# Attention in halves, operands in PSUM, small parts last and a new order in a fused attention and expert kernel

## The chip, the cores and the metric

The kernel runs on the 8 cores of one Trainium2 chip. Each core computes 512 of the 4096 tokens with its own copy of the weights; the cores don't talk to each other. The metric is the device time of the slowest core in microseconds. Lower is better.

## What is computed

Attention here is across the 16 heads of each token, so a token needs no other token. Then come a residual, a second normalisation, a router that picks 2 of 4 expert groups and 4 of 16 experts, and a feed-forward sum over a shared expert (352 rows) and all 16 experts (176 rows each), where experts that were not picked are weighted by zero.

```python
x = x + attn(layernorm(x))          # scores = einsum('bshd,bsHd->bshH', q, k) / sqrt(16); softmax; @ W_out + b_out
xn = layernorm(x)
scores = sigmoid(xn @ gate_w.T)     # combine: weights of the 4 picked of 16, else 0
g = silu(einsum('td,eid->tei', xn, W1)) * einsum('td,eid->tei', xn, W3) * combine[:, :, None]
y = einsum('tei,edi->td', g, W2)
z = silu(xn @ Ws1.T) * (xn @ Ws3.T) @ Ws2.T
x = x + y + z
```

## The kernel before

A core holds four tiles (TILES) of 128 tokens and 256 features. All weights of the core are loaded once, in 43 pieces of mostly 512 columns, and kept. A product in full precision is made of three cheaper ones (`product`, L794): each operand is split into a large part (hi, rounded) and a small part (lo, the rest), and hi x hi, hi x lo and lo x hi are added up in PSUM. So each weight piece must be split: ScalarE copies it to `w_hi` (`split_piece`, L227), then GpSimd (L407), or for the pieces in LO_ON_VECTOR VectorE (L459), subtracts to get `w_lo`. TensorE counts finished pieces in `wait_split`. GpSimd has also the power in each normalisation (`inverse_deviation`) and the bias (`add_bias`).

For each tile t the attention is a chain: normalise (`statistics`, `moments`, `variance`, `normalised` with norm 0), transpose on TensorE, split (`n1_hi`, `n1_lo`), queries and keys in one product of 512 columns, values in one of 256, copies out (`queries_keys_out`, `values_out`), 32 x 32 transpositions on VectorE (`qk_transposed`, `v_transposed`), scores of groups of tokens as small matmuls (`dots`), `maximum`, `shift`, `score_transposed`, exponential (`softmax_exp`), product with the values (`attended`), division (`divided`), transposition and output product (`att_transposed`, `projection`), `residual` into `xs`, and the second normalisation (norm 1) into `xm`, which is transposed into `xt`. The router's product goes into a part of the bank `pa`; `routing` is 15 small steps on VectorE that end in `comb`, the weights of the experts.

The feed-forward has TICKS = 28 steps k: four tiles by seven groups of rows (GROUP_ROWS: five of 512, one of 384, one of 224). In each, `up(k, 0)` fills the bank h1, `up(k, 1)` the bank h3, ScalarE does `silu(k)` from h1, VectorE `gated(k)` multiplies with h3 and the weights, TensorE transposes (`g_transposed`), ScalarE and VectorE split the result (`g_split`, `g_rest`), and `down(k)` adds 12 products (fewer in the small groups) to y. `finish(t)` adds y to `xs`, which is stored.

Each engine runs a list written out by hand, in order; a step that waits holds all that stand behind it on its engine. `filler` products on TensorE (L821) compute nothing of use. Line numbers in the rows of the trace are those printed here; h stands for h1 and h3.

## Time and profile before

| | before |
|---|---|
| median of 3 runs (lowest to highest) | 203.65 us (188.83 to 204.18) |
| profiled execution: its time | 190.49 us |
| its span, slowest core (all cores) | 188.7 us (184.4 to 188.7) |
| busy: TensorE, VectorE, ScalarE, GpSimd | 171.2, 113.3, 79.3, 59.4 us |
| chain that ended last: TensorE, VectorE, issue, ScalarE | 72%, 17%, 5%, 4% |
| weights: bytes read from memory | 11.49 MB, in the first 42 us |

Times in a trace count from the start of the span. PE is TensorE's matmuls, PEld its weight loads, DVE is VectorE, ACT ScalarE, POOL GpSimd. PEclk is the clock that TensorE was granted, as a share of 2.4 GHz. The chain that ended last is followed back from the last instruction, each time to what released it.

### The profile page before, as it was taken

The page shows a single profiled execution, that of the slowest core. Times are in us where ns is not written, and L with a number is a line of the kernel's source. Part 1 is how long each engine was busy: PE and PEld are TensorE (multiplying, and loading weights), DVE is VectorE, ACT ScalarE, POOL GpSimd, SP SyncE. Part 2 cuts the span into 40 slices and gives each one's busy share as a digit, 9 for nine tenths or more (in the row PEclk, how much of TensorE's full clock was granted, in tenths as well). Part 3 has the DMA queues.
Part 4 walks back from the last instruction along what each step waited for, and adds up shares of the span by engine and source line. Part 5 has one row for each costly group of instructions (what it writes and reads, how often), then busy time and mean ns, then how long its engine had stood idle before and what let it go on. Part 6 is the DMA issues. An engine that isn't in the chain of part 4 may idle for free.

```text
span 188.7 us, 3379 instructions; the slowest of 8 cores (184.4 to 188.7 us)
## 1 busy us (share of the span) xinstructions
PE 171.2 (91%) x1298; PEld 139.2 (74%) x1298; DVE 113.3 (60%) x302; ACT 79.3 (42%) x145; POOL 59.4 (31%) x64
## 2 busy tenths in 40 slices
PE   6879997898599996999999999999979998999992
PEld 3356555585586985998888899788958887888891
DVE  6469479979979699744656945265653323333441
ACT  0755787886177532213255284123442213222210
POOL 6357779999419999001000000001000000000000
PEclk9996999999789999999999999999999999999999
DMA  5999999930000000000000000000000000000000
GB/s 106 255 336 315 322 329 327 315 142 3 0 0 0 3 0 0 0 3 2 28 3 0 0 3 0 0 28 3 0 0 2 3 2 4 24 0 3 0 0 28
DMA packets 4784, 12.22 MB, mean 65 GB/s; under 512 B 640, under 2 KB 1920, under 8 KB 4768
## 3 DMA queue, kind: packets, MB, share of 16 engines
q1 hardware_dynamic: 4720, 11.88, 20.3%
q8 instruction: 10, 0.16, 0.3%
q0 software_dynamic: 48, 0.13, 0.2%
q14 instruction: 6, 0.05, 0.1%
HBM read 11.49 MB, written 0.52 MB: 64 GB/s over the span
## 4 chain that ended last, share of the span: by engine, by line
PE 72%; DVE 17%; issue 5%; ACT 4%; POOL 0%; DVEq 0%; POOLq 0%; ACTq 0%
PE h L798 30%; PE y L937 18%; PE h L821 7%; PE gps L920 6%; PE scores L798 3%; DVE work L524 3%; PE scores L851 2%; DVE g_lo L639 2%; DVE gsel L596 1%; PE pa L798 1%; DVE epick L598 1%; DVE g L631 1%; ACT g_hi L292 1%; PE ops L872 1%; PE pa L809 1%
## 5 line engine op out<-in xcount | busy, mean ns | idle before, releaser
L798 PE MATMUL h<-w_hi,xt 128*128 128x512 f32 (+2 forms) x224 | 66.4, 386 | 2.3 <-ACT g L285 2.3
L407 POOL TENSOR_TENSOR w_lo<-loaded,w_hi 128x512 fp32r<-128x512 f32 (+3 forms) x40 | 48.3, 1246 | 5.3 <-ACT w_hi L227 5.3
L798 PEld LDWEIGHTS h<-w_hi,xt 128*128 128x128 f32 x224 | 37.6, 191 | 9.3 <-ACT g L285 4.8
L292 ACT ACTIVATE g_hi<-gps 128x512 fp32r<-128x512 f32 (+2 forms) x28 | 15.5, 552 | 60.2 <-PE gps L920 60.2
L639 DVE TENSOR_TENSOR g_lo<-gps,g_hi 128x512 fp32r<-128x512 f32 (+2 forms) x28 | 17.7, 630 | 31.7 <-ACT g_hi L292 31.7
L798 PE MATMUL h<-w_lo,xt 128*128 128x512 f32 (+2 forms) x112 | 32.5, 371 | 0.0
L631 DVE SCALAR_TENSOR_TENSOR g<-g,comb,h 128x176 f32<-128x176 f32 (+6 forms) x88 | 25.1, 341 | 10.0 <-ACT g L285 8.0
L937 PE MATMUL y<-w_hi,g_hi 128*128 128x256 f32 (+1 forms) x100 | 28.9, 289 | 2.0 <-DVE g_lo L639 1.9
L937 PE MATMUL y<-w_lo,g_hi 128*128 128x256 f32 (+1 forms) x100 | 28.1, 281 | 0.0
L937 PE MATMUL y<-w_hi,g_lo 128*128 128x256 f32 (+1 forms) x100 | 28.0, 280 | 0.0
L285 ACT ACTIVATE g<-h 128x512 f32<-128x512 f32 (+2 forms) x28 | 15.3, 546 | 20.8 <-PE gps L920 20.6
L227 ACT ACTIVATE w_hi<-loaded 128x512 fp32r<-128x512 f32 (+3 forms) x43 | 23.4, 605 | 0.2
L413 POOL TENSOR_TENSOR rstd<-var,neg_half 128x1 f32<-128x1 f32 x8 | 4.4, 552 | 60.2 <-DVE var L494 60.2
L798 PEld LDWEIGHTS h<-w_lo,xt 128*128 128x128 f32 x112 | 20.6, 191 | 3.5
L937 PEld LDWEIGHTS y<-w_hi,g_hi 128*128 128x128 f32 (+1 forms) x100 | 18.8, 188 | 5.0 <-DVE g_lo L639 3.6
L821 PE MATMUL h<-ident 128*128 128x512 f32 x34 | 19.0, 690 | 1.6 <-POOL ident L425 1.6
L937 PEld LDWEIGHTS y<-w_lo,g_hi 128*128 128x128 f32 (+1 forms) x100 | 18.8, 188 | 0.7
L937 PEld LDWEIGHTS y<-w_hi,g_lo 128*128 128x128 f32 (+1 forms) x100 | 18.9, 189 | 0.0
L920 PE MATMUL gps<-ident,g 128*128 128x128 f32 (+1 forms) x100 | 16.0, 279 | 1.6 <-DVE g L631 1.6
L920 PEld LDWEIGHTS gps<-ident,g 128*128 128x128 f32 (+1 forms) x100 | 12.0, 143 | 2.3 <-DVE g L631 1.7
L821 PEld LDWEIGHTS h<-ident 128*128 128x128 f32 x34 | 7.0, 228 | 7.8 <-issue 6.2
L798 PE MATMUL scores<-w_hi,nt 128*128 128x512 f32 (+1 forms) x32 | 8.3, 353 | 1.4 <-DVE work L542 0.7
(95 smaller groups left out, 178.4 us busy)
## 6 DMA issues: line engine op xcount, KB each, us to landing
loaded<-weights SPq DMA_DIRECT2D x18, 512.0 KB, 16.0
loaded<-weights SPq DMA_DIRECT2D x4, 256.0 KB, 5.6
out<-xs SPq DMA_DIRECT2D x4, 128.0 KB, 1.7
xs<-x SPq DMA_DIRECT2D x1, 384.0 KB, 7.7
loaded<-weights SPq DMA_DIRECT2D x1, 192.0 KB, 16.0
xs<-x SPq DMA_DIRECT2D x1, 128.0 KB, 3.0
bias<-b_out POOLq DMA_DIRECT2D x1, 128.0 KB, 5.9
loaded<-weights SPq DMA_DIRECT2D x1, 128.0 KB, 18.8
```

The costliest lines, as they stand in the source:

```text
L227: copy(w_hi[:, piece_cols(k)], unsplit(k), ACT.Copy).then_inc(piece_hi, 1)
L285: copy(g[:, :n], h1[:, :n], ACT.Silu).then_inc(silu_done, 1)
L292: copy(g_hi[:r, :n], gps[:r, :n], ACT.Copy).then_inc(ghi_done, 1)
L407: tt(w_lo[:, piece_cols(k)], unsplit(k), w_hi[:, piece_cols(k)].bitcast(F32), ALU.subtract).then_inc(piece_lo_p, 1)
L413: tt(rstd[:, i:i + 1], var[:, i:i + 1], neg_half[:], ALU.pow).then_inc(n_rstd[norm], 1)
L524: vec.transpose(qkvt[:, s].rearrange("p t h -> p h t"), qkv[:, s]).then_inc(qkt_done, 1)
L631: last = vec.scalar_tensor_tensor(g[:, c0:c1], g[:, c0:c1], comb[t][:, e:e + 1], h3[:, c0:c1], ALU.mult, ALU.mult)
L639: vec.tensor_tensor(g_lo[:r, :n], gps[:r, :n], g_hi[:r, :n].bitcast(F32), ALU.subtract).then_inc(glo_done, 1)
L798: last = mm(to, left(lp, k), right(rp, k), start=(n == 0 and k == 0), stop=(n == 2 and k == KD - 1))
L821: mm(h1[:], ident[:], ident[:, None, :].broadcast_to([P, 4, P]), start=True, stop=True)
L920: last = nc.tensor.transpose(gps[:r, j * P:(j + 1) * P], g[:, j * r:(j + 1) * r], ident[:])
L937: last = mm(y[:, :D], gp[:r, rows], wp[:r, w], start=(grp == 0 and j == 0 and m == 0), stop=(grp == GROUPS - 1 and j == c - 1 and m == 2), ...
```

## The change

Queries and keys become two products of 256 columns (`qk(t, s)`, into two banks), each with its own copy (`qk_out`) and transposition. The softmax goes in halves: `score_transposed(t, h)`, `softmax_exp(t, h)`, `attended(t, h)`. `divided` becomes three steps, and its result `ao` shares the buffer of `xm` and no longer that of `xn`. The router's scores `sig`, the chosen ones `wsel` and the reciprocals `rden` lie in PSUM; the routing loses one step (`gsel`), 14 are left. The residual is added in PSUM, the second normalisation reads it there, and ScalarE copies it to `xs` (`x1_out`). In `product` and `down` the products that need the small part of the activations come last, with a wait of their own, and in tile 0 also those that need `w_lo`. VectorE takes 12 pieces for 3, GpSimd 31 for 40. There are 9 fillers of half the width for 17. `exp_next`, an exponential of one column into an unused tile, is called once, after silu(20). All five engines' lists are in a new order, and routing and division are spread between other steps.

```diff
-LO_ON_VECTOR = {0, 2, 8}
+LO_ON_VECTOR = {0, 1, 20, 22, 24, 30, 31, 34, 38, 39, 40, 41}
...
-        xn_all = sb("xn", [P, 2 * D])
-        xn, ao = [xn_all[:, i * D:(i + 1) * D] for i in range(2)], xn_all[:].rearrange("p (h d) -> p h d", d=PAD)
-        xm = [sb(f"xm{i}", [P, D]) for i in range(2)]
+        xn = [sb(f"xn{i}", [P, D]) for i in range(2)]
+        xm_all = sb("xm", [P, 2 * D])
+        xm, ao = xm_all[:, :D], xm_all[:].rearrange("p (h d) -> p h d", d=PAD)
...
-        qk_bank, v_bank = scores[:, :BANK], scores[:, BANK:]
+        qk_ps_at = [scores[:, :D], scores[:, BANK:BANK + D]]
+        v_ps_at = scores[:, D:BANK]
...
+        sig, wsel, rden = pa[:, D:D + E], pa[:, D + E:D + 2 * E], ops[:, :HEADS]
...
-            def softmax_exp(t):
-                act.wait_ge(scoret_done, t + 1)
-                copy(scoret[:], scoret[:], ACT.Exp, scale=float(HD) ** -0.5).then_inc(exp_done, 1)
+            def softmax_exp(t, h):
+                act.wait_ge(scoret_done, 2 * t + h + 1)
+                half = scoret[:, h * BANK:h * BANK + BANK]
+                copy(half, half, ACT.Exp, scale=float(HD) ** -0.5).then_inc(exp_done, 1)
+            def exp_next():
+                copy(idle[:], ident[:, :1], ACT.Exp)
+            def x1_out(t):
+                act.wait_ge(n_stats[1], t + 1)
+                copy(xs[t], pa[:, :D], ACT.Copy).then_inc(x1_out_done, 1)
...
             inverse_deviation(0, 0)
-            split_piece(1)
+            split_piece(2, 3)
             add_bias(0)
...
+            split_piece(6, 7, 8, 9, 10, 11)
+            inverse_deviation(1, 0)
+            split_piece(12, 13, 14)
+            add_bias(1)
+            split_piece(15, 16, 17, 18, 19, 21, 23, 25, 26, 27, 28, 29)
+            inverse_deviation(1, 1)
+            split_piece(32, 33, 35, 36, 37, 42)
...
             def residual(t):
-                vec.tensor_tensor(xs[t], pa[:, :D], xs[t], ALU.add).then_inc(x1_done, 1)
+                vec.tensor_tensor(pa[:, :D], pa[:, :D], xs[t], ALU.add).then_inc(x1_done, 1)
...
                     elif n == 6:
-                        vec.tensor_scalar(gsel[:], left[:, 0:4], -2.0, None, ALU.is_lt).then_inc(route, 1)
-                    elif n == 7:
-                        vec.tensor_tensor(epick[:, 0:E].rearrange("p (g e) -> p g e", g=4), by_group,
-                                          gsel[:, :, None].broadcast_to([P, 4, 4]), ALU.mult).then_inc(route, 1)
+                        vec.scalar_tensor_tensor(epick[:, 0:E].rearrange("p (g e) -> p g e", g=4),
+                                                 left[:, 0:4, None].broadcast_to([P, 4, 4]), -2.0, by_group,
+                                                 ALU.is_lt, ALU.mult).then_inc(route, 1)
...
-                        vec.tensor_tensor(comb[t][:], wsel[:], wden[:].broadcast_to([P, E]), ALU.mult).then_inc(comb_done, 1)
+                        vec.tensor_scalar(comb[t][:], wsel, wden[:], None, ALU.mult).then_inc(comb_done, 1)
...
+                pair(0, 0, start=True)
+                if pieces:
+                    if lo:
+                        pe.wait_ge(lo, count)
+                    pair(1, 0)
+                    wait_split(pe, pieces)
+                    return pair(0, 1, stop=True)
+                pair(0, 1)
+                if lo:
+                    pe.wait_ge(lo, count)
+                return pair(1, 0, stop=True)
...
-                    mm(h1[:], ident[:], ident[:, None, :].broadcast_to([P, 4, P]), start=True, stop=True)
+                    mm(h1[:, :D], ident[:], ident[:, None, :].broadcast_to([P, 2, P]), start=True, stop=True)
...
-                at_least(pe, ao_done, t)
+                at_least(pe, att_done, t)
...
-                at_least(pe, gate_exp, t)
+                at_least(pe, comb_done, t)
...
+                pe.wait_ge(ghi_done, k + 1)
...
+                for j in range(c):
+                    onto(g_hi, w_hi, j, start=(grp == 0 and j == 0))
+                    onto(g_hi, w_lo, j)
                 pe.wait_ge(glo_done, k + 1)
                 for j in range(c):
+                    last = onto(g_lo, w_hi, j, stop=(grp == GROUPS - 1 and j == c - 1))
```

What this does on VectorE shows first behind tile 0's scores. Before, from the first `normalised` of later tiles (xn) to the division (att):

```order
L501 TENSOR_SCALAR xn<-xs,mv,rstd 128x256 x2
L494 TENSOR_SCALAR var<-mv 128x1
L506 TENSOR_TENSOR nt<-pa,nt 128x256
L501 TENSOR_SCALAR xn<-xs,mv,rstd 128x256
L459 TENSOR_TENSOR w_lo<-loaded,w_hi 128x512
L506 TENSOR_TENSOR nt<-pa,nt 128x256
L555 STREAM_TRANSPOSE xn<-ops 128x512
L557 RECIPROCAL rden<-xn 128x16
L561 TENSOR_TENSOR att<-xn,rden 128x256
L506 TENSOR_TENSOR nt<-pa,nt 128x256
L524 STREAM_TRANSPOSE work<-work 128x16x32 x2
```

After, from the shift of tile 0 (work<-scores,top) to the same division:

```order
L578 TENSOR_TENSOR work<-scores,top 128x1024
L543 TENSOR_TENSOR nt<-pa,nt 128x256
L585 STREAM_TRANSPOSE work<-work 128x512
L538 TENSOR_SCALAR xn<-xs,mv,rstd 128x256 x2
L585 STREAM_TRANSPOSE work<-work 128x512
L560 STREAM_TRANSPOSE work<-work 128x16x32
L543 TENSOR_TENSOR nt<-pa,nt 128x256
L560 STREAM_TRANSPOSE work<-work 128x16x32
L592 STREAM_TRANSPOSE xm<-ops 128x512
L543 TENSOR_TENSOR nt<-pa,nt 128x256
L595 RECIPROCAL ops<-xm 128x16
L600 TENSOR_TENSOR att<-xm,ops 128x256
```

The statistics of tiles 1 to 3 now stand ahead of the shift; the transposition of tile 0's scores comes in two halves with normalisations between them, tile 1's queries and keys are transposed before tile 0's division, and the weight piece is gone from here.

The second place is tile 0's routing on VectorE. Before, from the masking of the best groups (left) to the sum of the chosen scores (wden):

```order
L594 MATCH_REPLACE left<-best,gpick 128x10
L596 TENSOR_SCALAR gsel<-left 128x4
L598 TENSOR_TENSOR epick<-sig,gsel 128x16
L602 MEMSET hold 128x1
L603 MAX best<-epick 128x8
L605 MEMSET best 128x4
L607 MEMSET hold 128x1
L608 MATCH_REPLACE left<-best,epick 128x20
L610 SCALAR_TENSOR_TENSOR wsel<-left,sig 128x16
L612 TENSOR_REDUCE wden<-wsel 128x1
L614 RECIPROCAL wden<-wden 128x1
```

After, from the same step:

```order
L634 MATCH_REPLACE left<-best,gpick 128x10
L573 TENSOR_REDUCE top<-scores 128x16
L636 SCALAR_TENSOR_TENSOR epick<-left,pa 128x16
L578 TENSOR_TENSOR work<-scores,top 128x1024
L641 MEMSET hold 128x1
L642 MAX best<-epick 128x8
L644 MEMSET best 128x4
L646 MEMSET hold 128x1
L647 MATCH_REPLACE left<-best,epick 128x20
L649 SCALAR_TENSOR_TENSOR pa<-left,pa 128x16
L651 TENSOR_REDUCE wden<-pa 128x1
L653 RECIPROCAL wden<-wden 128x1
```

gsel is gone, sig and wsel are columns of pa, and tile 2's maximum (top) and shift stand between the routing's steps.

The third is TensorE behind the transposition of tile 0's second normalisation (pa<-ident,xm). Before:

```order
L809 MATMUL pa<-ident,xm 128x128 x2
L872 MATMUL ops<-work,vg 64x64 x16
L798 MATMUL pa<-w_hi,xt 128x16 x2
L798 MATMUL pa<-w_lo,xt 128x16 x2
L798 MATMUL pa<-w_hi,xt 128x16 x2
L798 MATMUL h<-w_hi,xt 128x512 x2
L798 MATMUL h<-w_lo,xt 128x512 x2
L798 MATMUL h<-w_hi,xt 128x512 x4
L798 MATMUL h<-w_lo,xt 128x512 x2
L798 MATMUL h<-w_hi,xt 128x512 x2
L851 MATMUL scores<-work 64x64 x32
```

After:

```order
L907 MATMUL pa<-ident,xm 128x128 x2
L954 MATMUL ops<-ident,work 128x128 x4
L878 MATMUL h<-w_hi,xt 128x512 x4
L878 MATMUL h<-w_lo,xt 128x512 x2
L878 MATMUL pa<-w_hi,xt 128x16 x4
L878 MATMUL pa<-w_lo,xt 128x16 x2
L966 MATMUL ops<-work,vg 64x64 x8
L944 MATMUL scores<-work 64x64 x32
L878 MATMUL h<-w_hi,xt 128x512 x4
L878 MATMUL h<-w_lo,xt 128x512 x2
L966 MATMUL ops<-work,vg 64x64 x8
L878 MATMUL h<-w_hi,xt 128x512 x4
```

The first up product (h<-w_hi,xt) now stands ahead of the router (pa<-w_hi,xt) and of tile 1's attended product, and in each product those with the small weights (w_lo) come last.

## Rows read from the trace of the kernel before

**Rows 1.** Busy time by stretch: stretch, length, PE, PEld, DVE, ACT, POOL; clock, DMA, GB/s

```profile
15.38:38.03 22.65, 20.43 (x163) 12.38 (x164) 18.08 (x32) 17.94 (x35) 19.04 (x20) 0.93 0.99 323
40.32:50.42 10.10, 6.93 (x89) 5.32 (x88) 9.44 (x29) 5.28 (x10) 8.76 (x8) 0.95 0.01 3
50.42:90.32 39.90, 37.85 (x259) 33.17 (x259) 29.95 (x75) 16.75 (x32) 20.26 (x18) 0.97 0.00 1
90.32:186.14 95.82, 91.70 (x660) 79.89 (x658) 45.44 (x148) 31.27 (x54) 0.55 (x1) 1.00 0.02 5
```

**Rows 2.** Timeline of TensorE: start, duration, instructions, [idle before, releaser]

```profile
13.90 1.48 PE L851 MATMUL scores<-work 32*64 32x64 f32 x64 [1.09 <-DVE work L524]
...
16.21 5.72 PE L821 MATMUL h<-ident 128*128 128x512 f32 x10
...
40.32 0.71 PE L798 MATMUL h<-w_hi,xt 128*128 128x512 f32 x2
...
50.42 1.06 PE L920 MATMUL gps<-ident,g 128*128 128x128 f32 x4
...
90.32 0.60 PE L920 MATMUL gps<-ident,g 128*128 128x128 f32 x4
```

**Rows 3.** Timeline of VectorE, 11 to 39 us

```profile
11.90 1.94 DVE L524 STREAM_TRANSPOSE work<-work 128x512 f32<-128x512 f32 x2 [1.86 <-ACT work L241]
...
16.70 1.22 DVE L542 TENSOR_TENSOR work<-scores,top 128x1024 f32<-128x1024 f32 x1
...
23.83 0.42 DVE L506 TENSOR_TENSOR nt<-pa,nt 128x256 fp32r<-128x256 f32 x1 [2.88 <-ACT nt L233]
...
26.53 0.72 DVE L555 STREAM_TRANSPOSE xn<-ops 128x512 f32<-128x512 f32 x1 [0.84 <-PE pa L809]
...
27.57 0.96 DVE L561 TENSOR_TENSOR att<-xn,rden 128x256 f32<-128x256 f32 x1
...
37.11 0.92 DVE L501 TENSOR_SCALAR xm<-xs,mv,rstd 128x256 f32<-128x256 f32 x1
```

**Rows 4.** Timeline of VectorE, tile 0's routing

```profile
41.51 0.18 DVE L581 TENSOR_SCALAR sig<-sig 128x16 f32<-128x16 f32 x1
...
42.85 1.33 DVE L596 TENSOR_SCALAR gsel<-left 128x4 f32<-128x4 f32 x1
...
47.10 0.78 DVE L617 TENSOR_TENSOR comb<-wsel,wden 128x16 f32<-128x16 f32 x1
```

**Rows 5.** Timeline of VectorE, tile 2's routing

```profile
98.24 0.17 DVE L581 TENSOR_SCALAR sig<-sig 128x16 f32<-128x16 f32 x1
...
99.56 0.17 DVE L596 TENSOR_SCALAR gsel<-left 128x4 f32<-128x4 f32 x1
...
101.21 0.18 DVE L617 TENSOR_TENSOR comb<-wsel,wden 128x16 f32<-128x16 f32 x1
```

**Rows 6.** Timelines of VectorE and GpSimd: single operations, and GpSimd's last 16 pieces

```profile
24.17 0.41 DVE L501 TENSOR_SCALAR xn<-xs,mv,rstd 128x256 f32<-128x256 f32 x1
24.49 0.68 DVE L459 TENSOR_TENSOR w_lo<-loaded,w_hi 128x512 fp32r<-128x512 f32 x1
...
60.44 0.68 DVE L639 TENSOR_TENSOR g_lo<-gps,g_hi 128x512 fp32r<-128x512 f32 x1
...
56.58 19.19 POOL L407 TENSOR_TENSOR w_lo<-loaded,w_hi 128x512 fp32r<-128x512 f32 x16
```

**Rows 7.** Busy time by stretch, 49 to 53 us (columns as in Rows 1)

```profile
49.00:53.00 4.00, 3.59 (x13) 3.25 (x14) 3.24 (x6) 1.87 (x4) 0.08 (x1) 0.57 0.00 0
```

**Rows 8.** Chain that ended last, in order of time: start, duration, what

```profile
36.05 2.34 PE scores L798 x12
...
136.88 1.28 ACT L285
...
159.42 2.83 PE h L798 x12
...
164.11 2.83 PE h L798 x12
```

More of the change, by code:

```diff
@@ L275, in router_exp @@
                 act.wait_ge(gate_ps, t + 1)
[L277 to L278 removed]
+                copy(sig, sig, ACT.Exp, scale=-1.0).then_inc(gate_exp, 1)
             def silu(k):
@@ L686, in _ @@
             variance(1, 0)
-            shift(1)
-            score_transposed(1)
+            v_transposed(1)
             normalised(1, 0)
+            qk_transposed(2, 0)
             n2_lo(0)
-            qk_transposed(2)
-            routing(0, *range(15))
-            divided(1)
+            score_transposed(1, 0)
+            qk_transposed(2, 1)
+            score_transposed(1, 1)
+            routing(0, 0, 1, 2, 3, 4, 5)
+            maximum(2)
+            routing(0, 6)
+            shift(2)
@@ L694, in _ @@
+            routing(0, 7, 8, 9, 10, 11, 12, 13)
             gated(0)
-            maximum(2)
-            att_lo(1)
+            divided(1, 0)
             g_rest(0)
             gated(1)
+            split_piece(20)
+            divided(1, 1)
+            divided(1, 2)
+            score_transposed(2, 0)
+            split_piece(22, 24)
+            g_rest(1)
+            att_lo(1)
+            gated(2)
+            v_transposed(2)
+            qk_transposed(3, 0)
             residual(1)
+            g_rest(2)
@@ L700, in _ @@
             statistics(1, 1)
+            split_piece(30)
             moments(1, 1)
             variance(1, 1)
-            shift(2)
-            v_transposed(2)
-            score_transposed(2)
+            split_piece(31, 34)
             normalised(1, 1)
-            g_rest(1)
-            gated(2)
+            gated(3)
+            qk_transposed(3, 1)
+            g_rest(3)
             n2_lo(1)
-            g_rest(2)
-            routing(1, *range(15))
-            gated(3)
-            qk_transposed(3)
@@ L714, in _ @@
-            g_rest(3)
             gated(4)
-            divided(2)
+            routing(1, 0, 1)
+            split_piece(38)
             g_rest(4)
+            split_piece(39, 40)
+            routing(1, 2)
             gated(5)
+            split_piece(41)
+            routing(1, 3, 4)
+            score_transposed(2, 1)
+            g_rest(5)
+            gated(6)
+            routing(1, 5)
+            g_rest(6)
+            routing(1, 6, 7, 8, 9)
+            maximum(3)
+            v_transposed(3)
@@ L719, in _ @@
+            routing(1, 10)
+            shift(3)
+            routing(1, 11, 12, 13)
+            finish(0)
+            gated(7)
+            divided(2, 0)
+            divided(2, 1)
+            score_transposed(3, 0)
+            g_rest(7)
+            divided(2, 2)
+            gated(8)
             att_lo(2)
-            gated(6)
-            g_rest(5)
+            score_transposed(3, 1)
+            g_rest(8)
             residual(2)
@@ L726, in _ @@
             normalised(1, 2)
-            gated(7)
-            g_rest(6)
-            n2_lo(2)
-            v_transposed(3)
-            finish(0)
-            g_rest(7)
-            gated(8)
-            g_rest(8)
             gated(9)
-            routing(2, *range(15))
             g_rest(9)
             gated(10)
-            maximum(3)
-            shift(3)
-            score_transposed(3)
+            n2_lo(2)
             g_rest(10)
@@ L792, in _, with product, pair @@
             mm = nc.tensor.matmul
-            def product(to, left, right):
-                for n, (lp, rp) in enumerate(((0, 0), (0, 1), (1, 0))):
+            def product(to, left, right, hi=None, lo=None, count=0, pieces=0):
+                def pair(lp, rp, start=False, stop=False):
                     for k in range(KD):
-                        last = mm(to, left(lp, k), right(rp, k), start=(n == 0 and k == 0), stop=(n == 2 and k == KD - 1))
-                return last
+                        last = mm(to, left(lp, k), right(rp, k), start=start and k == 0, stop=stop and k == KD - 1,
+                                  skip_group_check=True)
+                    return last
+                if pieces:
+                    pe.wait_ge(piece_hi, pieces)
+                if hi:
+                    pe.wait_ge(hi, count)
+                pair(0, 0, start=True)
+                if pieces:
+                    if lo:
[7 more added lines that the diff above has]
+                return pair(1, 0, stop=True)
             def weight(at, width, first, count):
```

494 lines of the change are left out of this document (262 added, 232 removed).

## The prediction

> **What bounds the kernel now.** I read the page first, whose shares stand in the table above; they are averages over stages. So I then cut the span at these places: the end of tile 0's score products (15.38 us), its second normalised tile (38.03), the first up product (40.32), the first transposition of a gated group (50.42), the one of group 7 (90.32) and the last product (186.14) [rows 1, 2]. Up to 50 us VectorE bounds: it is busy for 18.08 of 22.65 us in the first stretch and for 9.44 of 10.10 in the second. TensorE's 20.43 in the first is partly filler, for example 5.72 us from 16.21 [rows 2]. Behind 50 us TensorE bounds, with 37.85 of 39.90 and 91.70 of 95.82. There a group of 512 rows costs 4.69 us, from 159.42 to 164.11 [rows 8]. By columns the groups of 384 and 224 rows take 3.5 and 2.1, so a tile's seven groups take about 29.1.
>
> The sum goes against the profiled execution: a span of 188.70 and a time of 190.49. The three runs shown spread from 188.83 to 204.18 with a median of 203.65; my figure is for executions like the profiled one, and stands against 190.49, not against that median.
>
> **1. Up to the first up product: 40.32 becomes 32.1, gain 8.2.** The steps are walked along VectorE's new order, with these prices.
>
> (a) The queries' product is now separate from the keys' and its small part comes last. Half the columns save 0.7, the copy of half of them 0.2, and products that begin on the large part start about 0.5 earlier (estimates). So the two transpositions (1.94 us from 11.90 [rows 3]) begin about 1.4 earlier and hide the keys' copy. The score products start at 12.5 instead of 13.90 [rows 2].
>
> (b) From the end of these products to the normalised tile, 22.65 holds 18.08 of VectorE work [rows 1]. Out of it go tile 1's score transposition (about 1.25, a little above the 1.22 of the shift [rows 3], now behind), a weight piece (0.68 [rows 6]), about 0.5 of the 0.92 for the second normalisation and as much of the 0.96 for the attention's division [rows 3]: the operation on 256 columns takes 0.41 without a wait [rows 6], and these now read PSUM. Tile 1's statistics come in, at most 0.7. That leaves 15.9. Of the 4.57 that VectorE stood idle, 2.88 was for the copy of tile 1's transposed rows and 0.84 for the buffer that the attention's result shared with the first normalisation [rows 3]. The first goes with the five fillers before the attended product, which held TensorE until 21.9 [rows 2]; the second goes because the result now shares xm. I keep 1.4 of waits, for GpSimd's powers and the softmax halves: 17.3 in all, 5.3 less. Bounds: 15.9 without any wait, 20.5 with all of the old ones.
>
> (c) From the normalised tile to the first up product lie 2.3 now, with an attended product and the router in between [rows 2]. Both move behind it, and it starts on the large part alone, so I take 0.85, a transposition and a copy; bounds 0.6 and 2.3. 1.4 + 5.3 + 1.45 is about 8.2.
>
> **2. To the first gated transposition: gain 0.6 more.** Tile 0's routing runs from 41.51 to 47.88, 6.37 us [rows 4]; the same steps of tile 2, without GpSimd at work, run from 98.24 to 101.39, 3.15 [rows 5]. The difference is in steps such as gsel, 1.33 against 0.17. They now read or write PSUM, gsel is gone, and I take 3.15. Then VectorE has the routing, tile 2's maximum and shift at 1.22 each, a score transposition 1.25, keys 0.97, two smaller ones 1.3: 9.1. TensorE has three ups at 1.42 (a twelve-product pair takes 2.83 [rows 8]), scores 1.48 [rows 2], attended and router about 1.7, and tile 3's queries, keys and values, 2.1 to 2.34 [rows 8], pulled forward: 9.5. TensorE decides: 32.1 + 9.5 = 41.6, against 50.42. In addition 1.6 us of products (2.1 less one small transposition not yet done) are already done.
>
> **3. To the transposition of group 7: gain 1.5.** 39.90 is one tile of feed-forward (29.1), about 6.6 of attention products and 4.2 lost. Of that, the granted clock took a part: 0.57 on average between 49 and 53, that is 1.2 GHz for most of it, after TensorE had stood for 3 us; 4 x 0.43 = 1.7 lost over the fall [rows 7]. After the change the attention products are 4.9, so 34.0. VectorE's own work is 29.95 less 3.2 for tile 1's routing plus ten weight pieces at 0.68 [rows 1, 6]: 33.6. Two queues that full cannot run without waits. In the new order pieces 20, 22 and 24 stand ahead of the rest of group 1, pieces 30, 31 and 34 ahead of tile 1's second normalisation and of gated group 3, and ScalarE's copies of pieces 31 to 35 ahead of its split of group 2. Whoever waits behind them is the down product or the next gated transposition on TensorE. I count 0.4, 0.4, 0.2, 0.35, 0.7, 0.9, 0.75 and five smaller ones, 4.4 together: 38.4. Bounds: 34.0, and rival D. GpSimd itself sheds ten pieces of 1.20 (16 in 19.19 [rows 6]) and ends earlier.
>
> **4. To the end: gain 4.1.** 95.82 is two tiles (58.3), 24.9 of a third, about 6.0 of attention products and 6.6 lost in waits and drains. The down product now needs only the large part of g to begin and does eight of twelve products before the small one, which covers VectorE's subtraction. What I keep: one wait of 1.3, where the table load (1.28 [rows 8]) and silu of group 10 stand ahead of the split of group 9 on ScalarE; 0.65 at group 8; 0.55 elsewhere. 2.5 lost, 91.7. There are 16 table loads for 10, but the others, those around the idle exponential too, lie beside products and cost nothing as long as a silu has 2 us before its gated transposition; without that, 1.28 each. Bounds: 89.2, and 95.8 if nothing goes.
>
> **5. The clock: 0.9 back.** Nine half-width fillers stand for seventeen full ones, and TensorE now stands for about 2 us near 16. It fell once where that cost nothing and once where it cost 1.7 [rows 7]; I take half of the latter, between 0 and 1.7.
>
> The added waits (values for the copied queries, the attention's transposition for the routing before it, the second normalisation for the residual's copy) are answered before their turn in this walk. Loads and stores are issued as before. The sum: 8.2 + 0.6 + 1.5 + 4.1 - 0.9 = 13.5, so 190.5 becomes **177.0**.
>
> On operands in PSUM the rows show no price: the subtraction that reads PSUM takes 0.42 and the normalisation from SBUF 0.41, both 256 columns [rows 3, 6]. The Trainium skill, "VectorE: DVE Perf Modes", section on the TRN2 errata, has 120 cycles of fixed cost from PSUM and 58 from SBUF, which speaks against this part of the change. An estimate by that page is 62 cycles at 0.96 GHz, 65 ns, for six steps of the one routing on the path: 0.4, and a sum of 177.4.
>
> **The rivals.**
> A, the forecast: 173 to 181, chance 0.50.
> B, GpSimd late: the power for tile 0's second normalisation stands in its queue ahead of the pieces from 12 on, and holds them until VectorE's variance is there, near 30. Group 5's pieces then arrive 1 to 2 us before their product. Pieces on VectorE that hold GpSimd use that up: 3 us, 180. Chance 0.15. For it: GpSimd is busy 20.26 in the third stretch [rows 1].
> C, the change doesn't do what it says: the routing's steps wait as before although in PSUM. 3.2 for tile 0, and 1.6 of tile 1's that shows: 182. Against it: the subtraction of 512 columns that reads PSUM took 0.68 at 60.44, in the middle of GpSimd's 16 pieces [rows 6], and nothing on top. Chance 0.10.
> D, each VectorE piece waits for a whole operation of GpSimd, as gsel did (1.33 - 0.17 = 1.16 [rows 4, 5]): ten of them make the third stretch 45.2 instead of 38.4, and GpSimd, held 0.68 by each, loses 7, of which I put half on the path. 177 + 6.8 + 3.5 is 187 to 188, within 2%. Against it: the piece at 24.49 took 0.68 [rows 6]. Chance 0.13. The Trainium skill, "SBUF — State Buffer", section on two separate sides, has GpSimd's operations and VectorE's with two SBUF inputs, or in a mode that takes two ports, shut each other out for a whole instruction, which is this rival's mechanism; gsel's 1.33 agrees.
> F, slower: the clock falls in the emptier start and stays at 1.2 GHz behind 32 us. Each microsecond of products done there at half rate costs one more. 13.5 + 0.9 of them bring the time back to 190.5, and from about 18 it is slower by 2%: 195. For it: the fall at 49. Against: the clock was back by 53 [rows 7]. Chance 0.07.
> G: no waits left in stretch 3, 172. Chance 0.05.
>
> **How the numbers follow.** 177 is the likeliest. 172 to 186 holds A, B, C and most of G, about 0.78. A change of under 2% (186.7 to 194.3) is about what a measurement of this kernel can't tell from none. Faster: A, B, C, G, 0.80. Same: D, 0.13. Slower: F, 0.07.
>
> **What would show it.** Step 1: the first up product at 31 to 34, with VectorE near full from 14 on. Step 2: routing of tile 0 without any step near 1 us, gated transposition at 41 to 44. Step 3: TensorE's waits between there and group 7 on VectorE's g_rest and gated lines, 3 to 6 us; pieces on VectorE at 0.7 to 1.1. Step 4: 91 to 93 from group 7 to the last product, and one wait on ScalarE of about 1.3. Wrong if the clock is below 0.9 after 35, if pieces take near 1.9, or if an up product waits for GpSimd.

## The result, and the profile after

| | after |
|---|---|
| median of 4 runs (lowest to highest) | 178.52 us (178.05 to 179.28) |
| ratio to the kernel before (95%) | 0.942 (0.934 to 0.951) |
| profiled execution: its time | 179.28 us |
| its span, slowest core (all cores) | 177.5 us (174.7 to 177.5) |
| busy: TensorE, VectorE, ScalarE, GpSimd | 161.1, 112.8, 89.4, 50.2 us |
| chain that ended last: TensorE, VectorE, DMA, issue, ScalarE | 73%, 13%, 5%, 4%, 2% |

Faster by 5.8%; 177.0 was predicted, with a range of 172 to 186. The kernel before has now and then an execution near 204 us, in which two or four of its eight cores are granted a lower clock; the ratio leaves those out. In the profiled executions the 11.2 us between 190.49 and 179.28 lie as follows, beside the prediction.

| stretch | before | after | gain | predicted |
|---|---|---|---|---|
| start to the first up product | 40.32 | 36.45 | 3.9 | 8.2 |
| to the first gated transposition | 10.10 | 9.99 | 0.1 | 0.6 |
| to the one of group 7 | 39.90 | 37.39 | 2.5 | 1.5 |
| to the last product | 95.82 | 91.05 | 4.8 | 4.1 |
| clock, anywhere | | | in the first row | -0.9 |

These are single cores, each the slowest of its run. The median over the eight cores of the first up product's start is 40.2 before and 34.5 after, a gain of 5.7; of group 7's transposition 87.8 and 81.9, 5.9. The stretch between these two takes 47.4 us on every core after the change and took 46.2 to 50.0 before: the new order leaves no play there, and whatever a core loses in the head is in its time.

The busy time by stretch, of the changed kernel (columns as in [rows 1], which it answers):

```profile
15.86:34.69 18.83, 14.86 (x158) 12.59 (x155) 17.51 (x34) 12.63 (x28) 12.98 (x15) 0.77 0.98 325
36.45:46.44 9.99, 9.90 (x139) 8.48 (x139) 8.48 (x29) 7.30 (x14) 9.74 (x10) 1.00 0.55 197
46.44:83.83 37.39, 35.63 (x304) 30.81 (x303) 32.45 (x79) 25.11 (x47) 18.75 (x15) 1.00 0.02 5
83.83:174.88 91.05, 89.41 (x607) 80.22 (x605) 44.73 (x153) 38.55 (x64) 1.10 (x2) 1.00 0.01 4
28.00:36.00 8.00, 7.07 (x57) 6.65 (x50) 6.57 (x11) 5.10 (x12) 4.52 (x5) 0.57 0.97 323
```

VectorE is still the full engine of the first stretch, now 17.51 of 18.83. TensorE is full from 36 us on: 9.90 of 9.99, where before it was 6.93 of 10.10. The last row, beside [rows 7], shows a clock of 0.57 from 28 to 36, that is 1.2 GHz, the lower of the two levels, for most of it. The same milestones as in [rows 2], on TensorE:

```profile
14.03 1.90 PE L944 MATMUL scores<-work 32*64 32x64 f32 x64 [0.56 <-ACT work L254]
...
36.45 1.15 PE L878 MATMUL h<-w_hi,xt 128*128 128x512 f32 x4
...
46.44 0.60 PE L1007 MATMUL gps<-ident,g 128*128 128x128 f32 x4
...
83.83 0.38 PE L1007 MATMUL gps<-ident,g 128*128 128x128 f32 x2
```

VectorE, which answers [rows 3 to 5], where the same operations took 0.96 (att), 0.92 (xm) and, in the routing, up to 1.33:

```profile
21.24 2.81 DVE L538 TENSOR_SCALAR xn<-xs,mv,rstd 128x256 f32<-128x256 f32 x2
...
27.85 0.42 DVE L600 TENSOR_TENSOR att<-xm,ops 128x256 f32<-128x256 f32 x1
...
34.21 0.48 DVE L538 TENSOR_SCALAR xm<-pa,mv,rstd 128x256 f32<-128x256 f32 x1
...
38.87 0.18 DVE L621 TENSOR_SCALAR pa<-pa 128x16 f32<-128x16 f32 x1
...
43.75 0.18 DVE L649 SCALAR_TENSOR_TENSOR pa<-left,pa 128x16 f32<-128x16 f32 x1
...
44.37 0.23 DVE L656 TENSOR_SCALAR comb<-pa,wden 128x16 f32<-128x16 f32 x1
```

What reads or writes PSUM is short. What still goes from SBUF to SBUF is not: two first normalisations take 2.81 us, where one took 0.41 before [rows 6]. GpSimd is in three weight pieces just then:

```profile
21.31 3.87 POOL L441 TENSOR_TENSOR w_lo<-loaded,w_hi 128x512 fp32r<-128x512 f32 x3
```

ScalarE's first instructions, with its first table load:

```profile
6.26 1.28 ACT L237 ACT_TABLE_LOAD   x1 [6.26 <-PE pa L907]
7.55 0.38 ACT L237 ACTIVATE nt<-pa 128x256 fp32r<-128x256 f32 x1
7.84 1.14 ACT L231 ACTIVATE w_hi<-loaded 128x512 fp32r<-128x512 f32 x2
10.85 0.63 ACT L231 ACTIVATE w_hi<-loaded 128x512 fp32r<-128x512 f32 x1 [1.88 <-DMA loaded<-weights]
```

On TensorE, the chain of work that ended last has the queries, keys and values of tile 2, 18 products, ahead of the transposition of tile 0's second normalised tile, which VectorE had ready at 34.69 (34.21 + 0.48):

```profile
32.02 3.65 PE scores L878 x18
```

And what TensorE waited for, four of the larger waits, in total, number of times, longest:

```profile
PE scores L878 <- ACT w_hi L231: 2.0, 1, 2.0
PE pa L907 <- DVE xn L538: 1.7, 3, 0.7
PE y L1023 <- ACT g_hi L308: 1.6, 2, 1.1
PE y L1023 <- DVE g_lo L678: 1.6, 1, 1.6
```

One of the waits on g_hi is the one forecast at group 9. ScalarE's timeline has a table load there, as long as the one in [rows 8]:

```profile
95.36 1.28 ACT L301 ACT_TABLE_LOAD   x1 [1.65 <-PE gps L1007]
```

The chain of work that ended last shows it as 1.21 us ahead of ScalarE's silu, and then the split, for which the down product stood:

```profile
95.36 0.08 ACT L301
95.44 1.21 issue
96.65 0.60 ACT g L301
97.25 0.50 ACT g_hi L308
97.74 0.04 issue
97.79 0.74 PE y L1023 x4
```

### The profile page after: what moved, and what is told of

Its sections match the earlier page's. It is cut to its first block, busy times and chain, and to the rows that moved or that the text cites. A ratio compares the mean times of both kernels' runs of the same rounds, so it can differ in the third digit from the quotient of the medians.

```text
span 177.5 us, 3450 instructions; the slowest of 8 cores (174.7 to 177.5 us)
## 1 busy us (share of the span) xinstructions
PE 161.1 (91%) x1306; PEld 140.8 (79%) x1306; DVE 112.8 (64%) x311; ACT 89.4 (50%) x164; POOL 50.2 (28%) x55
## 4 chain that ended last, share of the span: by engine, by line
PE 73%; DVE 13%; DMA 5%; issue 4%; ACT 2%; POOL 1%; SPq 1%; DVEq 0%; ACTq 0%
PE h L878 35%; PE y L1023 18%; PE gps L1007 6%; DMA loaded<-weights 5%; PE scores L878 4%; PE scores L944 3%; PE pa L878 3%; DVE w_lo L493 3%; PE ops L966 2%; DVE g L670 2%; DVE work L560 2%; DVE work L585 1%; PE pa L977 1%; DVE xn L538 1%; DVE stats L517 1%
## 5 line engine op out<-in xcount | busy, mean ns | idle before, releaser
L878 PE MATMUL h<-w_hi,xt 128*128 128x512 f32 (+2 forms) x224 | 63.4, 381 | 0.1
L441 POOL TENSOR_TENSOR w_lo<-loaded,w_hi 128x512 fp32r<-128x512 f32 (+2 forms) x31 | 39.3, 1292 | 14.4 <-ACT w_hi L231 14.4
L878 PEld LDWEIGHTS h<-w_hi,xt 128*128 128x128 f32 x224 | 37.4, 189 | 5.1 <-issue 0.3
L678 DVE TENSOR_TENSOR g_lo<-gps,g_hi 128x512 fp32r<-128x512 f32 (+2 forms) x28 | 17.6, 630 | 34.1 <-ACT g_hi L308 34.0
L1023 PE MATMUL y<-w_hi,g_hi 128*128 128x256 f32 (+1 forms) x100 | 25.3, 285 | 1.6 <-ACT g_hi L308 1.6
L231 ACT ACTIVATE w_hi<-loaded 128x512 fp32r<-128x512 f32 (+3 forms) x43 | 24.0, 612 | 2.3 <-DMA loaded<-weights 2.3
L1023 PE MATMUL y<-w_lo,g_hi 128*128 128x256 f32 (+1 forms) x100 | 24.7, 280 | 0.0
L1023 PEld LDWEIGHTS y<-w_hi,g_hi 128*128 128x128 f32 (+1 forms) x100 | 18.8, 188 | 3.2 <-ACT g_hi L308 2.5
L1023 PEld LDWEIGHTS y<-w_lo,g_hi 128*128 128x128 f32 (+1 forms) x100 | 18.8, 188 | 0.7
L301 ACT ACTIVATE g<-h 128x512 f32<-128x512 f32 (+2 forms) x28 | 15.3, 548 | 7.9 <-PE gps L1007 5.5
L1023 PE MATMUL y<-w_hi,g_lo 128*128 128x256 f32 (+1 forms) x100 | 16.4, 281 | 1.6 <-DVE g_lo L678 1.6
L1023 PEld LDWEIGHTS y<-w_hi,g_lo 128*128 128x128 f32 (+1 forms) x100 | 13.7, 188 | 1.8 <-DVE g_lo L678 1.8
L878 PE MATMUL scores<-w_hi,nt 128*128 128x256 f32 x48 | 9.8, 319 | 3.4 <-ACT w_hi L231 2.0
L878 PEld LDWEIGHTS scores<-w_hi,nt 128*128 128x128 f32 x48 | 8.1, 222 | 4.4 <-ACT w_hi L231 2.4
L493 DVE TENSOR_TENSOR w_lo<-loaded,w_hi 128x512 fp32r<-128x512 f32 (+1 forms) x12 | 11.2, 961 | 0.1
```

Of the source, the lines that this page charges most:

```text
L231: copy(w_hi[:, piece_cols(k)], unsplit(k), ACT.Copy).then_inc(piece_hi, 1)
L301: copy(g[:, :n], h1[:, :n], ACT.Silu).then_inc(silu_done, 1)
L441: tt(w_lo[:, piece_cols(k)], unsplit(k), w_hi[:, piece_cols(k)].bitcast(F32), ALU.subtract).then_inc(piece_lo_p, 1)
L493: vec.tensor_tensor(w_lo[:, piece_cols(k)], unsplit(k), w_hi[:, piece_cols(k)].bitcast(F32), ALU.subtract).then_inc(piece_lo_v, 1)
L678: vec.tensor_tensor(g_lo[:r, :n], gps[:r, :n], g_hi[:r, :n].bitcast(F32), ALU.subtract).then_inc(glo_done, 1)
L878: last = mm(to, left(lp, k), right(rp, k), start=start and k == 0, stop=stop and k == KD - 1, skip_group_check=True)
```

## The experiments

No experiment leaves out part of the computation. Each was timed in three rounds against the kernel before on the same chip. "Ratio" is to the kernel before, with its 95% interval. Where a stretch is given without a core, it is the median of the eight. The first four runs shared one chip; between these and the others the ratio is the safer comparison.

### The changed kernel again

> The changed kernel once more, so that the three others of this call are compared with it on the same chip. 178 to 179 us; first up product at 34 to 36.5 us, the two first normalisations of tiles 2 and 3 together near 2.8 us on VectorE.

178.9 us (178.05 to 180.02), 0.941 (0.934 to 0.948). First up product 34.8 (34.0 to 35.2), group 7's transposition 82.3, the pair of normalisations 2.79.

### The head: GpSimd held back for two normalisations

```diff
             inverse_deviation(0, 3)
+            pool.wait_ge(n_out[0], TILES)
             split_piece(6, 7, 8, 9, 10, 11)
```

> GpSimd does not begin weight piece 6 before VectorE has made the first normalisations of tiles 2 and 3. Theory 1 (these two, from SBUF to SBUF, wait for whole pieces of GpSimd, and that is most of what step 1 missed): the pair falls from 2.8 to about 0.8 us, the first up product comes 1.5 to 2 us earlier, the time falls by 1 to 2 us. Theory 2 (the stretch is set by TensorE, which runs at half the clock from 28 to 36 us): the pair is short and the first up product moves by less than 0.5 us; time within 0.3 us of the control. Theory 3 (the pair is long by itself): it stays near 2.8 us.

177.24 us (177.07 to 177.29), 0.930 (0.925 to 0.936). VectorE and GpSimd there:

```profile
20.65 0.69 DVE L539 TENSOR_SCALAR xn<-xs,mv,rstd 128x256 f32<-128x256 f32 x2
```

```profile
21.42 7.54 POOL L441 TENSOR_TENSOR w_lo<-loaded,w_hi 128x512 fp32r<-128x512 f32 x6 [0.67 <-DVE xn L539]
```

The pair fell from 2.79 to 0.69, the first up product came 1.3 us earlier (33.5), and the time fell by 1.7, all for a wait of 0.67 on GpSimd. Theory 1 holds, a little short of its 1.5 to 2 in the head. Theory 3 is out. Theory 2 is out on the median, but it has a part: on cores 2, 4 and 6 the normalised tile is ready at 31.7 to 32.3 and TensorE comes to its transposition 1.2 us later, so that the first up product starts at 33.9 to 34.5 there (clock 0.79 from 28 to 36 us on core 6).

### Operands back in SBUF

```diff
-        sig, wsel, rden = pa[:, D:D + E], pa[:, D + E:D + 2 * E], ops[:, :HEADS]
+        sig_all, wsel_all, rden_all = sb("sig", [P, E]), sb("wsel", [P, E]), sb("rden", [P, HEADS])
+        sig, wsel, rden = sig_all[:], wsel_all[:], rden_all[:]
...
-                vec.tensor_tensor(pa[:, :D], pa[:, :D], xs[t], ALU.add).then_inc(x1_done, 1)
+                vec.tensor_tensor(xs[t], pa[:, :D], xs[t], ALU.add).then_inc(x1_done, 1)
```

> Only the memory of operands is undone: the router's scores, the chosen weights, the reciprocals and the residual sum lie in SBUF again; order of instructions and waits are otherwise those of the changed kernel (ScalarE's copy of the residual sum to SBUF goes, as VectorE writes it there). Theory 1 (VectorE's operations between SBUF tiles wait for GpSimd's running one): routing of tile 0 has steps near 1 us again and grows by 2 to 4 us, second normalisation and attention's division back to about 0.95; the time rises by 3 to 5 us, to 181.5 to 183.5. Theory 2 (the steps were covered by TensorE's work anyway): less than 1 us.

181.21 us (180.39 to 181.72), 0.951 (0.945 to 0.957): 2.3 more than the control, between the two theories. VectorE:

```profile
27.77 1.18 DVE L595 TENSOR_TENSOR att<-xm,rden 128x256 f32<-128x256 f32 x1
...
34.51 1.14 DVE L533 TENSOR_SCALAR xm<-xs,mv,rstd 128x256 f32<-128x256 f32 x1
...
39.16 0.84 DVE L616 TENSOR_SCALAR sig<-sig 128x16 f32<-128x16 f32 x1
...
44.15 0.81 DVE L644 SCALAR_TENSOR_TENSOR wsel<-left,sig 128x16 f32<-128x16 f32 x1
...
45.40 0.81 DVE L651 TENSOR_SCALAR comb<-wsel,wden 128x16 f32<-128x16 f32 x1
```

Each waits for GpSimd again, as theory 1 says; but it adds only 1.1 us up to the first up product, 0.3 to the first gated transposition (10.3 for 10.0, as TensorE has work there) and 1.0 to group 7.

### Small parts first again

```diff
                 if pieces:
                     pe.wait_ge(piece_hi, pieces)
+                    wait_split(pe, pieces)
                 if hi:
                     pe.wait_ge(hi, count)
+                if lo:
+                    pe.wait_ge(lo, count)
                 pair(0, 0, start=True)
...
+                pe.wait_ge(glo_done, k + 1)
                 for j in range(c):
                     onto(g_hi, w_hi, j, start=(grp == 0 and j == 0))
                     onto(g_hi, w_lo, j)
-                pe.wait_ge(glo_done, k + 1)
-                for j in range(c):
                     last = onto(g_lo, w_hi, j, stop=(grp == GROUPS - 1 and j == c - 1))
```

> Only 'small parts last' is undone: every product waits for the small part of its moving operand before it begins, as before the change; order of instructions as in the changed kernel. Theory 1 (step 4: the down product's eight of twelve products cover VectorE's subtraction): a wait of 0.1 to 0.4 us comes back at most down products, so that the last three quarters grow by 3 to 4 us and the head by 0.5 to 1; total 181.5 to 183. Theory 2 (the searched order already gives the subtraction its time): less than 1 us.

191.48 us (190.67 to 194.39), 1.006 (1.001 to 1.010): 12.6 more than the control, three times the most that theory 1 gave. The whole gain is gone. The first up product comes at 36.2 (1.4 later), the stretch from the first gated transposition to group 7's takes 40.4 (3.0 more), the rest 7.5 more. TensorE's waits:

```profile
PE y L1017 <- DVE g_lo L678: 7.8, 8, 2.6
PE scores L878 <- DVE w_lo L493: 2.8, 1, 2.8
```

In the new order the down product stands where ScalarE's copy is there and VectorE's subtraction is not. The waits listed are only the longest: from one group of 512 rows to the next it is 4.97 us in the last quarter, 4.61 in the control, 0.36 more, while the twelve products of a group take 1.49 and 1.52. The page counts such short waits in part as busy time, since the ends of products are modelled; that would be why it has TensorE busy for 166.1 us, and for 161.5 in the control.

### The same in the kernel before

The edit is the one above the other way round, put into `product` and `down` of the kernel before, with their new waits.

> The kernel before with only 'small parts last' put in: every product begins on the large parts and waits for the small one where it needs it; order, halves and memory as before the change. Theory 1 (it is worth what its removal from the changed kernel cost, 12.6 us): 177 to 179 us. Theory 2 (most of that is the new order, which places the down product right behind its gated group and leans on it; in the old order the small part was mostly there in time): 1 to 4 us less than before, 186.5 to 189.

186.71 us (184.46 to 188.28), 0.972 (0.961 to 0.983): 4.5 less than the kernel before beside it (191.21). Theory 2, at its far end: the same edit is worth some 3% (1.7 to 3.9) in the old order and nearly 7% in the new one. In the old order TensorE had less to wait for at this place, as the kernel before shows:

```profile
PE y L937 <- DVE g_lo L639: 1.9, 4, 0.9
```

### The new order without either

> The changed kernel without both: operands in SBUF again and small parts waited for at the start of a product, so that the new order of instructions and the halves of the attention stand alone. Theory 1 (the two add up): 178.7 + 2.3 + 12.6 = 193.6 us, slower than before. Theory 2 (the waits overlap, each hides part of the other): 191.5 to 192.5 us.

194.65 us (193.46 to 196.06), 1.021 (1.013 to 1.030). Theory 1: the two losses add up. What is left of the change, the new order with the halves, the pieces on VectorE and the fillers, by itself makes the kernel 2% slower; with small parts last it makes it faster (0.951 against 0.972 for the old order, operands in SBUF in both). No run parts the order from the halves or the fillers.

### Operands and small parts in the old order

The kernel before with both edits; ScalarE's copy of the residual sum (`x1_out`), which the old list does not have, was put right ahead of `n2_hi`.

> The kernel before with 'small parts last' and with the changed kernel's memory of operands (the router's scores, the chosen weights, the reciprocals and the residual sum in PSUM, gsel's step folded into the next one, with the waits that this needs), but its old order and its undivided attention. Theory 1 (the pieces add up, and what is left to the order and the halves is most of the gain): 186.7 less 2 to 3, so 184 to 185 us, some 6 us above the changed kernel. Theory 2 (in the old order too the routing holds the first gated group back, and the memory is worth more there, since its routing runs in one go for 6.4 us): 181 to 183 us.

191.4 us (187.38 to 193.92), 0.989 (0.981 to 0.997): slower than small parts alone, against both theories. On the core whose clock stayed at 1.000, VectorE's routing of tile 0 runs from 40.27 to 43.34, 3.07 us, so the operands did what they are meant to. But ScalarE:

```profile
32.14 2.71 ACT L228 ACTIVATE w_hi<-loaded 128x512 fp32r<-128x512 f32 x5
34.87 1.06 ACT L265 ACTIVATE work<-work 128x1024 f32<-128x1024 f32 x1
35.95 0.38 ACT L273 ACTIVATE xs<-pa 128x256 f32<-128x256 f32 x1
```

The residual's copy stands behind five weight pieces and the exponential, the second normalisation waits for it, and TensorE waits for that 6.3 us in four places. The edit made a wait of its own, so it doesn't tell what the operands are worth in the old order. It does show that a sum kept in PSUM needs its copy out placed with care.

### Weight pieces back to GpSimd

```diff
-LO_ON_VECTOR = {0, 1, 20, 22, 24, 30, 31, 34, 38, 39, 40, 41}
+LO_ON_VECTOR = {0, 1}
```

with the ten in GpSimd's list, in order.

> The ten weight pieces that the change gave to VectorE go back to GpSimd, in their order; all else as in the changed kernel. Theory 1 (rivals B and D together: pieces on VectorE wait for whole pieces of GpSimd and hold the feed-forward of tile 0 up by about 3 us): the stretch from the first gated transposition to that of group 7 falls from 37.4 to 34.5 us and the time to about 175.5. Theory 2 (GpSimd, with 40 pieces of 1.25 us, can't have the last groups' pieces ready): up and down products of groups 4 to 6 wait for GpSimd's pieces and the time rises by 3 to 8 us, to 182 to 187.

176.91 us (176.44 to 177.31), 0.928 (0.921 to 0.934), 2 less than the control. Theory 1 by its sign, but not by its 2.9 us in that stretch: it takes 36.6 against 37.4, 0.8 less, and group 7's transposition comes at 80.9 for 82.3. Only on core 1, whose first up product is the latest (35.49), does it take 35.5, 1.9 less. What a piece on VectorE cost shows in the control:

```profile
48.37 1.53 DVE L493 TENSOR_TENSOR w_lo<-loaded,w_hi 128x512 fp32r<-128x512 f32 x1
...
51.08 3.48 DVE L493 TENSOR_TENSOR w_lo<-loaded,w_hi 128x512 fp32r<-128x512 f32 x2
...
59.60 0.67 DVE L493 TENSOR_TENSOR w_lo<-loaded,w_hi 128x512 fp32r<-128x512 f32 x1
60.46 1.28 DVE L493 TENSOR_TENSOR w_lo<-loaded,w_hi 128x512 fp32r<-128x512 f32 x2
```

```profile
48.07 7.62 POOL L441 TENSOR_TENSOR w_lo<-loaded,w_hi 128x512 fp32r<-128x512 f32 x5 [1.83 <-ACT w_hi L231]
...
60.62 0.93 POOL L447 TENSOR_TENSOR rstd<-var,neg_half 128x1 f32<-128x1 f32 x1 [4.93 <-DVE var L528]
```

While GpSimd runs its five pieces from 48.07 to 55.69, VectorE's take 1.5 to 1.8; with no piece on GpSimd, 0.67 to 0.69. And GpSimd's five take 1.52 each, 1.25 on average in the kernel without VectorE's. Theory 2 shows in one wait of 0.5 to 0.6, on seven of the eight cores:

```profile
PE h L871 <- POOL w_lo L441: 0.6, 1, 0.6
```

Core 1 has no such wait. So with all ten pieces on GpSimd, a core that is late in the head makes up most of it: first up products spread over 1.5 us (33.96 to 35.49), group 7's transpositions over 0.35 (80.67 to 81.02). The slowest core counts, so the time can gain more (2) than the stretch does in the median (0.8).

### Fillers for the clock

Nine more `filler` products before the first up product, at the places that the expectation names.

> Nine more idle products of 256 columns for TensorE in the gaps before the first up product (two before the first score products, one more behind tile 0's grouped values, one each behind the second normalised transposition, behind tile 1's keys, behind the first attended half, behind the fourth normalised transposition, two behind the attention's transposition). Theory 1 (the clock at 1.2 GHz in two or three stretches before 36 us is what the rest of step 1's miss comes from, and comes from TensorE's gaps): the clock stays at 2.4 GHz from 20 to 36 us, the first up product comes 1 to 2 us earlier and the time falls by as much, to 176.5 to 177.5. Theory 2 (VectorE sets the stretch, and the fillers get in the way): the clock is held but the first up product comes no earlier than 35 us; time within 0.5 us of 178.7, or more.

178.9 us (178.06 to 179.74), 0.938 (0.931 to 0.945): no change. Busy time from 20 to 36 us, the control first, then with the fillers (columns as in [rows 1]):

```profile
20.00:36.00 16.00, 14.06 (x155) 12.46 (x156) 14.79 (x24) 11.64 (x27) 12.51 (x12) 0.79 0.99 304
```

```profile
20.00:36.00 16.00, 14.72 (x169) 11.37 (x169) 15.72 (x25) 11.89 (x27) 12.52 (x13) 1.00 1.00 308
```

They held the clock. From tile 0's score products to the first up product it is 20.3 us, 0.7 less than in the control; but with two fillers ahead of them the score products start at 14.3, 0.6 later (on the profiled core the clock was 0.50 from 10 to 15 us, with these fillers in it). The 0.7 lies in one place: from the end of the score products to the normalised tile it is 17.75 us in both runs, from there to the first up product 1.06 for 1.78. Neither theory as written: the clock was worth 0.7, and nearly as much was lost ahead of it.

### ScalarE's first table load out of the way

```diff
             act.wait_ge(consts, 3)
 
+            exp_next()
             n1_hi(0)
```

> The changed kernel with one idle exponential at the head of ScalarE's list, ahead of its first copy of tile 0's transposed rows, so that the first table load (1.28 us, at 6.50 in the changed kernel, at 5.02 in the kernel before) no longer stands behind the wait for these rows. Theory 1 (step 1's part (a) missed because the change put this copy, with its table load behind its wait, ahead of the first weight pieces): the first pieces' large parts come 1.3 us earlier, tile 0's score products at about 13.2 instead of 14.0, the time 0.5 to 1 us lower. Theory 2 (the values' weights, landing at 9.7 to 10.9, set the score products): they stay within 0.3 us of 14.0, and the time is unchanged.

177.95 us (177.59 to 180.03), 0.942 (0.932 to 0.952). ScalarE:

```profile
0.74 1.28 ACT L274 ACT_TABLE_LOAD   x1 [0.74 <-PEq L1232]
6.26 0.38 ACT L237 ACTIVATE nt<-pa 128x256 fp32r<-128x256 f32 x1 [4.02 <-PE pa L908]
```

The score products come at 12.8 instead of 13.8 and the first up product at 33.8 instead of 34.8: theory 1 for the head, though not all of this 1.0 is the load's. The score products end only 0.3 earlier (15.0 for 15.3), as on six of the cores they ran in part at the lower clock and took 1.7 to 2.3 us for 1.5; and from the normalised tile to the first up product it is 1.3 for 1.8. In the time it is not resolved; on two of the cores the first up product still came at 34.7 and 34.8, and the slowest core counts.

### All mends together, and with fillers

GpSimd's wait, the ten pieces and the idle exponential as above, and on ScalarE:

```diff
+            g_split(9)
             silu(10)
-            g_split(9)
```

> Four mends together: GpSimd waits for the four first normalisations before piece 6; the ten pieces back to GpSimd; the split of group 9 ahead of silu of group 10 on ScalarE; the idle exponential at ScalarE's head. Theory 1 (each lies on the path and they add up: 1.5, 1.8, 1.2 and 0.5 to 1): 173.5 to 174 us. Theory 2 (what the head gains is lost where GpSimd, now begun later and with ten more pieces, holds an up product): 175.5 to 176.5.

174.53 us (173.9 to 175.04), 0.921 (0.914 to 0.929), against 0.941 for the changed kernel: 2% faster than it and the fastest here. First up product 33.0 (31.2 to 34.1), to the first gated transposition 10.0, to group 7's 36.7. TensorE's waits for g_hi, 1.6 in the changed kernel, are down to

```profile
PE y L1018 <- ACT g_hi L308: 0.5, 1, 0.5
```

The stretch from group 7 to the last product takes 89.7 for 91.0. Near theory 1, short by about 0.5 us. The spread of the first up product, 3 us between cores of one run, goes with their mean clock: 0.976 to 0.99 on the three cores at 31.2 to 31.7, 0.96 to 0.97 on the others.

> The same, with six more idle products on TensorE, all behind tile 0's score products (two behind the grouped values, one behind the second normalised transposition, one behind tile 1's keys, two behind the attention's transposition). Theory 1 (they hold the clock at 2.4 GHz from 18 to 34 us, and with VectorE's waits gone TensorE sets the stretch): 1 us less than without them. Theory 2 (VectorE sets it still): the clock is held and the time is within 0.4 us.

175.02 us (174.16 to 177.67), 0.923 (0.913 to 0.933): theory 2 as far as the time goes, no gain that can be measured. The clock was not wholly held: 0.87 to 1.00 on the eight cores from 18 to 34 us (0.81 to 1.00 without these fillers), and from 12 to 18 us still 0.50 to 0.72 on five of them.

## Why the prediction was right, and where it wasn't

The sign, the size and the range were right: 11.2 us of the 13.5 came. One step carries the miss. The sum came nearer than its steps: on the profiled cores step 1 was short by 4.3 us and step 2 by 0.5, and against this stood the 0.9 that step 5 had set aside for the clock and 1.7 that steps 3 and 4 brought beyond their terms. That these met is luck.

**Step 1 failed, in all three of its parts.** It gave 32.1 for the first up product; 36.45 was measured, and 34.5 on the median core. Part (a), "the score products start at 12.5", took the queries' shorter product and copy to decide. It did not see that the change puts the copy of tile 0's transposed rows ahead of the first weight pieces in ScalarE's list, so that the table load stands behind that wait; the first piece was copied at 7.84, in the kernel before at 6.32. With the load out of the way the score products start at 12.8. Part (b) gave 17.3 us from the end of these to the normalised tile, for 18.8 measured (18.4 on the median core, 16.8 with GpSimd held back). It took what stays in SBUF at its old price. The two first normalisations of tiles 2 and 3 stood, in the new order, where GpSimd runs pieces: 2.81 for a price of 0.82. The attention's division and the second normalisation, which the change moves to PSUM, came at the 0.42 and 0.48 that it took. Part (c) gave 0.85 from the normalised tile to the first up product, for 1.76 measured (34.69 to 36.45) and 1.3 on the median core. It let only a transposition and a copy stand there; but the 18 products of tile 2's queries, keys and values stood ahead of that transposition and took 3.65 us at a clock of 0.50 (29 to 35 us), where step 2 had priced such products at 2.1 to 2.34. Before the clock fell, TensorE had been busy for 0.57, 0.62 and 0.57 of the three microseconds from 24 to 27. Step 5 priced the clock at 0.9, with a place near 16; it fell there and again here. By the run with fillers it is worth about 0.7 on the median core, all of it in part (c).

**Step 2 was right in mechanism**: tile 0's routing has no step near 1 us, and TensorE decides the stretch, 9.90 of 9.99, for the 9.5 counted. Its further gain of 0.6 is 0.1 as the profiled cores go. On the median core the stretch is even 1.3 longer (8.7 before): the profiled core of before was its run's last there.

**Step 3 was near**, 37.4 for 38.4 (gain 1.4 on the median core), but not by the waits that it counted: of 4.4 us in a dozen places the trace lists one of 1.6, for g_rest behind the pieces 22 and 24 on VectorE, and TensorE was busy for 35.6 us where 34.0 was counted. Rival D was half there: pieces on VectorE do wait for pieces of GpSimd, but only those that meet one: four of the ten take 1.55, 1.77, 1.78 and 1.25, six pass in 0.4 to 0.7. The mean of the ten was 1.02, within the 0.7 to 1.1 forecast, and giving them back saved about 2 us. The row on which D was doubted, 0.68 at 24.49, was a piece that waited for none. Rival B, GpSimd late, came only as one wait of 0.6, with all ten back.

**Step 4 was right**, 91.05 for 91.7, with the wait of about 1.3 at group 9 on ScalarE, and small parts last as the reason. What the prediction had no term for is how much hangs on that: 12.6 us in the new order, 4.5 in the old. Order and small parts are one change; priced apart, the order with what came with it comes out at a loss.

**Rival C**, that the steps wait as before although in PSUM, is out: 0.18 and 0.23 beside GpSimd at work, 0.81 and 0.84 with the operands back in SBUF. **Rival F** came only in part: the clock fell, but it was at 1.00 from 36 us on.

The Trainium skill, "SBUF — State Buffer", section on two separate sides, has a VectorE operation with two SBUF inputs shut out for the whole of a GpSimd operation that reads SBUF, and the other way round. The pieces of 1.53 beside 0.67, and GpSimd's 1.52 beside 1.25, agree with it. The Trainium skill, "VectorE: DVE Perf Modes", section on the TRN2 errata, has 120 cycles of fixed cost from PSUM and 58 from SBUF, 62 more, by which the sum would have been 177.4. They are seen at 256 columns (0.47 in the control for the second normalisation from PSUM, 0.41 for a first one from SBUF); the routing of tile 0 in one go took 3.07 in PSUM with a step fewer, 3.15 [rows 5] in SBUF, so they decided nothing.

**Still open**: why the clock falls on some cores of a run and not on others, when all run the same instructions; and what the halves of the attention are worth without the order.

## What to carry to other kernels

Work that VectorE does from SBUF to SBUF is to be priced by what GpSimd does at that moment, and each such operation that a new order moves has to be looked up again, also those that the change doesn't touch; one wait on GpSimd in the right place can free two operations on the path. When a list starts with an instruction that waits, look whether a table load stands behind that wait, and give it an idle instruction ahead. An order that was made with one dependency loosened should be priced together with it: put the dependency back, and the order can be worth less than nothing.

## What the runs showed of the hardware that was not expected

- A normalisation of 256 columns from SBUF to SBUF took 0.41 beside an idle GpSimd, two in a row 0.69; beside GpSimd's weight pieces two took 2.81. From PSUM one took 0.47 beside them. Not every operation waits: with its operand in SBUF the reciprocal of 16 columns took 0.25 and the reduction behind it 0.17, in the midst of GpSimd's pieces, where the addition ahead of them took 0.84.
- A table load can stand behind the wait of the instruction that needs it: the first one comes at 6.26 and 6.50 with the wait, at 0.74 with an idle exponential ahead, and the one at 95.36 came after a wait of 1.65. It need not: the load at 102.45 in the changed kernel ran at once, and its instruction waited another 0.96 behind it. Which it is has to be read from the trace.
- The clock fell to half in the head at different times in one and the same program: from 15 to 18 and from 28 to 35 us on core 2 of the changed kernel, from 12 to 13, 20 to 23 and 31 to 33 on core 1 of the control (0.50 to 0.52 there).
